# Softmax attention: the diagonal blocks of four heads in one PSUM bank, copied by ScalarE and masked by GpSimd, with loads tile by tile

**Trace summary.** How to read it: one execution, slowest core, us unless ns; L and a number is a source line. 1 busy time by engine, 2 the same in 40 slices (tenths; PEclk the granted TensorE clock), 3 DMA queues, 4 the chain that set the end, 5 groups by cost and what they waited for, 6 DMA issues and landing times. The chain is left out here.

```text
span 2740.2 us, 37674 instructions
## 1 busy us (share of the span) xinstructions
PE 2396.3 (87%) x13418; PEld 1032.8 (38%) x13418; DVE 1976.9 (72%) x4137; ACT 1440.3 (53%) x2836; POOL 385.9 (14%) x439
## 2 busy tenths in 40 slices
PE   5745699999999999999999999983889897766798
PEld 3422233333333343333333333322444444544455
DVE  3315599999988888998889888502555555999676
ACT  1322356666777777777777777770112113544454
POOL 3241000000000001100000000010111111343342
PEclk9876799999999999999999999995999998888799
DMA  3543200000300000400000000002011000000001
GB/s 97 183 161 96 87 11 20 4 8 11 87 11 11 11 11 30 112 15 11 11 11 11 5 5 5 5 12 89 27 29 40 25 21 1 1 1 1 1 24 39
DMA packets 93530, 91.70 MB, mean 33 GB/s; under 512 B 10400, under 2 KB 80816, under 8 KB 93360
## 3 DMA queue, kind: packets, MB, share of 16 engines
q1 hardware_dynamic: 93360, 89.48, 10.6%
HBM read 55.37 MB, written 33.82 MB: 33 GB/s over the span
## 5 line engine op out<-in xcount | busy, mean ns | idle before, releaser
L718 DVE TENSOR_REDUCE mx<-ps 128x1 f32<-128x512 f32 (+3 forms) x2304 | 1307.0, 638 | 230.7 <-PE ps L651 131.4
L700 ACT ACTIVATE pb<-ps 128x512 f32<-128x512 f32 (+3 forms) x2304 | 1087.3, 589 | 552.2 <-PE ps L669 550.3
L669 PE MATMUL ps<-qb,kb 98*128 98x512 bf16 (+3 forms) x2304 | 803.9, 367 | 48.4 <-DMA qb<-cr 36.0
L648 PE MATMUL ps<-kb,qb 96*128 96x512 bf16 (+3 forms) x2304 | 791.4, 369 | 49.3 <-POOL kb L739 39.7
L684 PE MATMUL ps<-pb,vb 128*32 128x512 f32 (+2 forms) x4608 | 516.3, 566 | 1.1 <-POOL pb L745 1.1
L669 PEld LDWEIGHTS ps<-qb,kb 98*128 98x128 bf16 x2304 | 218.0, 97 | 437.2 <-ACT pb L700 225.5
L648 PEld LDWEIGHTS ps<-kb,qb 96*128 96x128 bf16 x2304 | 220.4, 98 | 388.2 <-DVE mx L718 215.0
L745 POOL TENSOR_SCALAR_AFFINE_SELECT pb<-pb 128x512 f32<-128x512 f32 x128 | 81.3, 635 | 1551.0 <-ACT pb L700 1550.8
L875 PE MATMUL ps<-w_e,xt_c 128*128 128x512 f32 x512 | 239.8, 617 | 21.9 <-ACT xt_c L989 21.9
L684 PEld LDWEIGHTS ps<-pb,vb 128*32 128x32 f32 x4608 | 120.7, 109 | 232.3 <-issue 133.2
L1348 DVE SCALAR_TENSOR_TENSOR w_inv<-col_inv,sc_inv,w_inv 128x64 f32<-128x64 f32 x512 | 152.7, 371 | 2.3
(11 more groups left out here) (253 smaller groups left out, 1894.4 us busy)
## 6 DMA issues: line engine op xcount, KB each, us to landing
kb<-k_parts SPq DMA_DIRECT2D x192, 64.0 KB, 2.7
qb<-q_parts SPq DMA_DIRECT2D x192, 64.0 KB, 2.4
v_ones<-v_a SPq DMA_DIRECT2D x8, 1024.0 KB, 6.5
vb<-v_ones SPq DMA_DIRECT2D x32, 256.0 KB, 3.3
attn_sums<-ob SPq DMA_DIRECT2D x32, 256.0 KB, 2.1
q_parts<-part SPq DMA_DIRECT2D x24, 256.0 KB, 2.6
k_parts<-part SPq DMA_DIRECT2D x24, 256.0 KB, 4.6
x_a<-in_L_attn_x SPq DMA_DIRECT2D x8, 512.0 KB, 4.4
```

Of the source, the lines that this page charges most:

```text
L648: mm = pe.matmul(ps[:, bank, 0:wide], qb[0:KROWS, n % QSLOTS, j, s * P:(s + 1) * P], kb[g % 2][0:KROWS, j, b * T:b * T + wide], start=True ...
L669: pe.matmul(ps[:, u % SSLOTS, o:T], kb[g % 2][0:SROWS, j, c * P:(c + 1) * P], qb[0:SROWS, n % QSLOTS, j, o:T], start=True, stop=True).then ...
L700: act.activation(pb[:, q % PSLOTS, j, o:T], ps[:, u % SSLOTS, o:T], ACT.Exp).then_inc(sem["probs"], 1)
L718: dve.tensor_reduce(mx[:, n % 2, j, s, b:b + 1], ps[:, bank, 0:wide], AX, ALU.max).then_inc(sem["max_used"], 1)
```

**Starting point.**

| What | Value |
|---|---|
| Time before | 2743.26 us, median of 3 runs (2740.97 to 2751.27) |
| Profiled execution | 2742.2 us, its span 2740.2 us |
| Busy, whole span | PE 87%, DVE 72%, ACT 53%, POOL 14% |
| Attention | about 188 to 1865 us of the span |
| Busy from 500 to 1700 us, of 1200 us | PE 1197.4, DVE 1072.1, ACT 859.9, POOL 55.9 |
| Granted TensorE clock there | 1.00; 0.50 to 0.91 from 200 to 380 us |
| Mask matmuls, line 651 | 512, as 128 query sub-tiles times 4 heads |
| SyncE, one tile's first loads | keys 6 transfers in 2.85 us, queries 6 in 2.77 us, values 0.43 us |
| Landing, median after the issue | keys 2.7 us, queries 2.4 us, values 3.3 us |

**Computes.**

```python
Lq = x.shape[1]                                   # 4096
a = jnp.einsum('bqhd,bkhd->bhqk', q, k) / Dh ** 0.5
mask = jnp.tril(jnp.ones((1, 1, Lq, Lq), dtype=jnp.bool_))
a = jnp.where(mask, a, NEG_INF)
a = jax.nn.softmax(a, axis=-1)
o = jnp.einsum('bhqk,bkhd->bqhd', a, v)
```

**Modification.** The mask matmuls go. For each query sub-tile, TensorE writes the diagonal 128 x 128 blocks of the four heads side by side into one ring bank (four matmuls); ScalarE copies the bank to SBUF, GpSimd writes the mask value above the diagonal, and VectorE takes the four maxima in one reduction. The rest of the diagonal block, s x 128 columns left of it, stays a plain reduction. The order has the four diagonal units of a tile among its first plain units, and VectorE reduces each five plain units or so later than TensorE computes it. The rows of ones, until now two memsets by GpSimd that TensorE waited for before its first matmul, come by DMA from a small tile of ones and are awaited only by the scores. SyncE loads tiles 0, 1 and 2 at first and then one tile after each tile's rows; the keys and values of a later head group are loaded in pieces, after the stores of five tiles, rather than at once after one.

```diff
--- before.py
+++ after.py
@@ -436,7 +436,25 @@
 BATCH = 2
 AHEAD = 150
 CHUNKS = [(n, c) for n, t in enumerate(ORDER) for c in range(SUB * (t + 1))]
-MAXIMA = [(n, s, b, j) for n, t in enumerate(ORDER) for s in range(SUB) for b in range(t + 1) for j in range(G)]
+
+DIAGONAL = "d"
+DSLOTS = SUB
+
+
+def tile_maxima(n, first, gap):
+
+
+    plain = [(n, s, b, j) for s in range(SUB) for b in range(ORDER[n] + 1) if b < ORDER[n] or s for j in range(G)]
+    out = []
+    for i, u in enumerate(plain):
+        out.append(u)
+        if i >= first and (i - first) % gap == 0 and (i - first) // gap < SUB:
+            out.append((n, (i - first) // gap, DIAGONAL))
+    return out
+
+
+MAXIMA = [u for n in range(len(ORDER)) for u in tile_maxima(n, 0, 2)]
+REDUCED = [u for n in range(len(ORDER)) for u in tile_maxima(n, 5, 2)]
 CHUNK_NO = {x: i for i, x in enumerate(CHUNKS)}
 LAST_CHUNK = [CHUNK_NO[(n, SUB * (t + 1) - 1)] for n, t in enumerate(ORDER)]
 CUT = [q for q, (n, c) in enumerate(CHUNKS) if c >= SUB * ORDER[n]]
@@ -518,16 +536,21 @@
             if q == LAST_CHUNK[n] and at["s"] % G == 0:
                 asked[n] = pe
         else:
-            n, s, b, j = MAXIMA[at["m"]]
-            diagonal = b == ORDER[n]
-            wide = (s + 1) * P if diagonal else T
-            pe = start + wide / 2400 + (0.1 if diagonal else 0.0)
-            dve = max(dve, pe + HOP) + wide / 960 + 0.065
-            m_free.append(dve + RELEASE)
-            if (s, j) == (SUB - 1, G - 1) and diagonal:
-                dve += 0.9
+            u = MAXIMA[at["m"]]
+            n, s, b = u[:3]
+            wide = T if b == DIAGONAL or b < ORDER[n] else s * P
+            if b == DIAGONAL:
+                pe = start + wide / 2400 + 0.02
+                act = max(act, pe + HOP) + wide / 1200 + 0.06
+                m_free.append(act + RELEASE)
+            else:
+                pe = start + wide / 2400
+                dve = max(dve, pe + HOP) + wide / 960 + 0.065
+                m_free.append(dve + RELEASE)
+            if at["m"] + 1 == len(MAXIMA) or MAXIMA[at["m"] + 1][0] > n:
+                dve += 0.9 + SUB * 0.6
                 max_end[n] = dve
-            order.append(("m", n, s, b, j))
+            order.append((DIAGONAL if b == DIAGONAL else "m",) + (u[:2] if b == DIAGONAL else u))
             at["m"] += 1
         tiled = kind == "a"
     return order
@@ -536,10 +559,28 @@
 def attend(nc, io, k, ps, scr):
     names = [f"k_in{i}" for i in range(NT)] + [f"v_in{i}" for i in range(NT)] + [f"q_in{i}" for i in range(QSLOTS)] + \
             [f"rows_in{i}" for i in range(QSLOTS)] + [f"stored{i}" for i in range(OSLOTS)] + \
-            ["scores", "probs", "cut", "summed", "max_ps", "max_used", "neg_max", "turned", "out_sb", "dve", "ones"]
+            ["scores", "probs", "cut", "summed", "max_ps", "max_used", "neg_max", "turned", "out_sb", "dve", "ones", "ones_b", "diag", "diag_cut", "diag_max"]
     order = attend_order()
-    ring = [st for st in order if st[0] in "mt"]
+    ring = [st for st in order if st[0] in ("m", "t", DIAGONAL)]
     ring_no = {u: i for i, u in enumerate(ring)}
+    diag_no = {u: i for i, u in enumerate(u for u in ring if u[0] == DIAGONAL)}
+    freed = {u: i for i, u in enumerate(u for u in ring if u[0] != DIAGONAL)}
+    reduced = [(DIAGONAL,) + u[:2] if u[2] == DIAGONAL else ("m",) + u for u in REDUCED]
+    turns = [u for u in ring if u[0] == "t"]
+    final = {}
+    for u in reduced:
+        final[u[1]] = u
+    after = {}
+    for i, u in enumerate(ring):
+        if u[0] == "t":
+            last = [x for x in ring[:i] if x[0] == "m"][-1]
+            after.setdefault(last if last[1] > u[1] else final[u[1]], []).append(u)
+    vector_order = [x for u in reduced for x in [u] + after.get(u, [])]
+    assert sorted(u[1] for u in vector_order if u[0] == "t") == list(range(len(turns)))
+    tile_units = {}
+    for u in ring:
+        if u[0] != "t":
+            tile_units.setdefault(u[1], u)
     cut_no = {q: i for i, q in enumerate(CUT)}
     AV, RING = SSLOTS, SSLOTS + 1
     NTL = len(ORDER)
@@ -553,11 +594,13 @@
         vb = [sb(f"vb{p}", [P, N // P, G * 2 * DH]) for p in range(2)]
         qb = sb("qb", [P, QSLOTS, G, T], BF16)
         pb = sb("pb", [P, PSLOTS, G, T])
-        mx = sb("mx", [P, 2, G, SUB, NT])
+        mx = sb("mx", [P, 2, G, SUB, 2 + NT - 1])
+        db = sb("db", [P, DSLOTS, G, P])
         nm = sb("nm", [P, G, SUB])
         cb = sb("cb", [P, 2, SUB, G, 2], BF16)
         cr = sb("cr", [2 * G, 2, T], BF16)
         ob = sb("ob", [P, OSLOTS, T])
+        onesb = sb("onesb", [SROWS - KROWS, T], BF16)
 
         def uses(n, slots):
 
@@ -579,6 +622,11 @@
                         sp.dma_start(qb[r * DH:(r + 1) * DH, n % QSLOTS],
                                      qv[a, n // NT][:, :, ORDER[n] * T:(ORDER[n] + 1) * T]).then_inc(q_in[n % QSLOTS], 16)
 
+                def load_ones(p):
+                    for j in range(G):
+                        sp.dma_start(kb[p][KROWS:SROWS, j, :].rearrange("r (i n) -> r i n", n=T),
+                                     bc(onesb[:, :], 1, [SROWS - KROWS, NT, T])).then_inc(sem["ones"], 16)
+
                 def load_k(g, i):
                     if g:
                         sp.wait_ge(k_in[i], 96 * g)
@@ -600,22 +648,33 @@
                     for j in range(G):
                         sp.dma_start(qb[KROWS:SROWS, n % QSLOTS, j], cr[2 * j:2 * j + 2, n % 2]).then_inc(rows_in[n % QSLOTS], 16)
 
-                for i in range(NT):
+                def load_tile(i):
                     load_k(0, i)
                     load_q(i)
                     load_v(0, i)
+
+                load_tile(0)
+                load_tile(1)
+                sp.wait_ge(sem["ones_b"], 1)
+                load_ones(0)
+                load_tile(2)
                 for st in order:
                     n = st[1]
                     if st[0] == "t":
                         send_rows(n)
+                        if n + 3 < NT:
+                            load_tile(n + 3)
                     elif st[0] == "s" and G * CHUNK_NO[st[1:3]] + st[3] == G * LAST_CHUNK[n] + G - 1 and n + QSLOTS < NTL:
                         load_q(n + QSLOTS)
                     elif st[0] == "a" and CHUNK_NO[st[1:]] == LAST_CHUNK[n]:
                         store(n)
-                        if n == 1 or n % NT == NT - 1 and n // NT + 2 < NG:
-                            for i in range(NT):
-                                load_k(1 if n == 1 else n // NT + 2, i)
-                                load_v(1 if n == 1 else n // NT + 2, i)
+                        if n == 3:
+                            load_ones(1)
+                        for g in range(1, NG):
+                            m = n - (1 if g == 1 else (g - 1) * NT - 1)
+                            for i in ((0, 1), (2, 3), (4, 5), (6,), (7,))[m] if 0 <= m < 5 else ():
+                                load_k(g, i)
+                                load_v(g, i)
                 for n in range(NTL - OSLOTS, NTL):
                     sp.wait_ge(stored[n % OSLOTS], 16 * uses(n, OSLOTS))
 
@@ -624,7 +683,11 @@
                 def ring_bank(u):
                     i = ring_no[u]
                     if i >= MSLOTS:
-                        pe.wait_ge(sem["max_used"], i - MSLOTS + 1)
+                        before = ring[i - MSLOTS]
+                        if before[0] == DIAGONAL:
+                            pe.wait_ge(sem["diag"], diag_no[before] + 1)
+                        else:
+                            pe.wait_ge(sem["max_used"], freed[before] + 1)
                     return RING + i % MSLOTS
 
                 seen_k, seen_v = set(), set()
@@ -634,21 +697,27 @@
                         pe.wait_ge(k_in[i], 96 * (g + 1))
                         seen_k.add((g, i))
 
-                pe.wait_ge(sem["ones"], 2)
                 for st in order:
                     n = st[1]
                     t, g = ORDER[n], n // NT
                     if st[0] == "m":
                         s, b, j = st[2:]
-                        if (s, b, j) == (0, 0, 0):
+                        if st == tile_units[n]:
                             pe.wait_ge(q_in[n % QSLOTS], 96 * uses(n, QSLOTS))
                         keys_here(g, b)
-                        wide = T if b < t else (s + 1) * P
+                        wide = T if b < t else s * P
                         bank = ring_bank(st)
-                        mm = pe.matmul(ps[:, bank, 0:wide], qb[0:KROWS, n % QSLOTS, j, s * P:(s + 1) * P],
-                                       kb[g % 2][0:KROWS, j, b * T:b * T + wide], start=True, stop=(b < t))
-                        if b == t:
-                            mm = pe.matmul(ps[:, bank, s * P:wide], k.identb[:, :], k.mask_qk[:, :], start=False, stop=True)
+                        pe.matmul(ps[:, bank, 0:wide], qb[0:KROWS, n % QSLOTS, j, s * P:(s + 1) * P],
```

(75 more changed lines are left out.)

**Forecast.** The prediction took the steady attention as bound by TensorE, VectorE close behind at nine tenths, and the first 150 us by waits. It summed 2743 - 40 (start) - 16 (steady part) = 2687 us, range 2660 to 2718 us.

**Outcome.** About level: a run takes 0.47% more time than it did.

The changed kernel takes 2758.09 us (median of 5 runs, 2754.25 to 2758.53), the kernel before 2743.06 us (5 runs): a ratio of 1.0047 with a 95% interval of 1.003 to 1.0063, so it is slower by half a per cent.

What follows compares the result with a forecast made beforehand.

Steps and rivals of the forecast that it cites:

- The start: First 150 us: TensorE begins near 197 us, 19 us earlier; most of the scores' 36.0 us waits gone; 40 us counted together.
- The steady part: Attention after the start: 512 mask matmuls at 52 ns cost TensorE 27 us, 16 us counted as gained; VectorE's work even.
- The rival named for a slower end: Copy and select delay VectorE 1.26 us at 128 diagonal units: 161 us against 56 saved, about 2820 us; slower: 0.04.
- The durations: In the new diagonal form: VectorE's reduction 683 ns, ScalarE's copy 622 ns, GpSimd's select 635 ns.

**Why the prediction of 2687 us was wrong.**

**The main cause of the slowdown is the order in which the engines are told to work, not the new instructions.** TensorE follows a list that a small model fixes ahead of time. The changed model charges VectorE for the four diagonal reductions of a tile, 2.4 us, at the tile's end, while VectorE's own list has them among the tile's first units. So TensorE's list asks for ring banks that VectorE has not freed, and TensorE waits with the next scores behind it; at the tile's end it turns the maxima too late, and VectorE waits. With the same instructions, and only these reductions counted where VectorE makes them, the kernel took 2711.2 us instead of 2758.1 us, and 2743.1 us before the change. VectorE's waits for the turned maxima fell from 37.0 to 4.9 us and TensorE's visible waits for a ring bank from 27.1 to 1.1 us, between 500 and 1700 us. A third effect shows at one place: a late turn put four small transfers of rows behind bulk loads in SyncE's list, and TensorE stood still for 9.2 us; this wait, too, is gone with the reductions counted in place. How much each of the first two is worth was not separated.

**The start: right.** The forecast counted 40 us for memsets that TensorE no longer awaits and for rows that no longer queue behind bulk loads. With the new loads and rows of ones alone TensorE began at 196.8 us instead of 216.2 us (the forecast said near 197), and the scores waited 12.0 us for rows instead of 36.0 us. The kernel took 2699.8 us against 2744.0 us, 44 us less, about the sum of the two; the forecast had allowed for a part being taken back by other work, and none was. The lead of 43.2 us, reached by the sixth tile, stayed for the rest of the attention.

**The steady part: this step failed.** The forecast took 27 us of TensorE time for the mask matmuls, counted 16 us of them as gained, and has no term for the new order. Measured against the kernel with the new loads alone, the new form lost 58 us: 11 us with the reductions counted in place, and 47 us more with the order as it was. With the 44 us of the start this gives +14 us, against +15 us measured. Two errors lie in the step.

First, it read the diff for the work of each engine and not for the order of the work. The line `dve += 0.9 + SUB * 0.6` stood in the diff, and so did a list that places the reductions elsewhere. This is the 47 us. With the new diagonal blocks and their order alone, and the old loads, the kernel took 2788.0 us, 44 us more than before.

Second, it took TensorE's busy share for a bound. TensorE showed 1197 of 1200 us busy. Yet with the mask matmuls simply left out, and nothing put in their place, the kernel went from 2699.8 to 2693.0 us, about 7 us instead of 27 us. The size is not sharp, but 27 us lie outside the interval, at least with the order as it was made for masks. The weight loads' waits for ScalarE rose from 146.6 to 195.0 us between 500 and 1700 us, which suggests that the freed time was filled with waiting between matmuls. The timeline shows how such waits hide: 512-column matmuls that follow one another at 0.22 us each have a row of 0.38 us, so a pause of up to 0.16 us leaves no idle time. The Trainium skill, "Perfetto Trace Analysis", section "Tensor Engine Instruction (MATMUL, LD_WEIGHTS)", says that the profiler estimates a matmul's end from its size and does not observe it; the rows here agree with that as far as they go, 0.38 us in spite of 0.22 us between starts.

**The rival named for a slower end: wrong mechanism.** It had VectorE wait for copy and select at each of the 128 diagonal units. In the trace VectorE waited 0.0 us for a masked block. Nor do the copies in ScalarE's queue explain the main part of the loss: with 41 us of copying, half of it, taken away the kernel took 2750.6 us instead of 2758.1 us.

**The durations were right.** Reduction, copy and select were put at 683, 622 and 635 ns and measured 677, 624 and 637 ns. No engine's sum was wrong by enough to matter; what failed lay between the engines.

**What stays open.** Even with the reductions counted in place the new diagonal form takes 2711.2 us, 11 us more than the old form with the new loads. Cutting ScalarE's copies to a quarter of their columns there gave 2705.7 us, within the spread of the runs, so the copies may be a part of it; the rest stays open.

**What to carry to other kernels.**

Where each engine follows a list fixed ahead of time, read a change to the list as carefully as a change to the work: work that is counted at one place and done at another makes the engines wait in turns, and no busy sum shows it. A step that comes late in such a list can also slip behind bulk loads in the list of transfers, as the rows did here for 9.2 us. Before a saving on an engine that shows as fully busy is counted, look at the pause between its starts and at what its weight loads wait for; the plain test is a run that leaves the work out. When a change has two parts with effects at different times, follow the lead from tile to tile: it tells which part gave and which took.

**What the runs showed of the hardware that was not expected.**

Taking 512 matmuls of 128 columns out, 380 of them in the stretch from 500 to 1700 us, moved the busy time of an almost fully busy TensorE there by about one microsecond (1197.93 to 1196.75 us of 1200) and the kernel by about 7 us. VectorE reduced 128 x 512 fp32 from SBUF to four maxima in 677 ns, and from PSUM to one in 681 ns: with place and number of outputs both changed, 4 ns apart; neither was changed alone. ScalarE's copy of a fourth of the columns, in four pieces of 32, took 302 ns against 624 ns, not a fourth of it. Four small transfers that were ready at 365.83 us were issued at 375.64 us, because 18 other transfers stood before them in SyncE's list.
